# Pick products written as 64 adjacent PSUM columns, read with a step by ScalarE

## The chip, the core and the metric

The kernel runs on one core of one Trainium2 chip. The metric is the device time of one execution in microseconds (us), as the median of several runs. Its profile comes from one further execution.

## What is computed

Sixteen batches of 256 tokens, each token a row of 256 numbers, pass through a cross attention and then through a feed-forward layer that picks experts:

```
x = x + _L0_xattn_ref(_layernorm(x), ctx_1024, ctx_1024, w_q, w_k, w_v, 1)
x = x + _L0_ffn_ref(_layernorm(x), w_q, keys, expert_down, expert_up, norm_w)

xn = _rmsnorm(x, norm_w)
q = (xn @ w_q.T).reshape(b, t, H, 2, DK)
sim1 = jnp.einsum('bthd,hkd->bthk', q[..., 0, :], keys[:, :, 0, :])
sim2 = jnp.einsum('bthd,hkd->bthk', q[..., 1, :], keys[:, :, 1, :])
...
fs, pk = jax.lax.top_k(all_sc, K)
fi = jnp.take_along_axis(all_idx, pk, axis=-1)
wd = expert_down[fi]
wu = expert_up[fi]
hidden = jax.nn.gelu(jnp.einsum('btd,bthkd->bthk', xn, wd), approximate=False)
hidden = hidden * jax.nn.relu(fs)
return jnp.einsum('bthk,bthkd->btd', hidden, wu)
```

There are 8 heads of 64 keys on each of two sides, 8 picks a head, so 64 picks a token among 4096 experts.

## The kernel before

The kernel gathers no expert. Instead it computes the products of every token with all 4096 experts, multiplies them by a score table S that is zero wherever an expert was not picked, and multiplies the result by all rows of expert_up. The 4096 experts are 32 tiles (NE) of 128, taken in 16 slots a batch (SLOTS, two tiles a slot). All float32 factors of these products are split into f16 parts.

The loop over `it` is a pipeline of four stages, which all run in the same 16 slots: "front" (attention, normalisation and similarities of batch it), "pick" (from similarities to S for batch it-1), "dense" (products with expert_down for batch it-2) and "tail" (the last products with expert_up for batch it-3). Each engine has its own program, written out slot by slot; the order on an engine is that order, and engines meet at semaphores. GpSimd works in the setup only, and SyncE's queue carries the loads of x and ctx and the store of the output.

In one slot TensorE does, in this order: 12 dense products of 256 columns (L985) into one of three banks; one product that subtracts the high part (L991); 12 products with up (L967, L969); in slots 7 to 14 (S_AT) a burst of pick products (L1017); and in slots 8 to 11 six similarity products (L1096). Slots 7 and 12 to 14, without similarity products, are short, the others long.

The pick expansion works on 16 tokens (GT) a burst, counted in each 128-token half of the batch. VectorE makes for each of the 16 token positions a one-hot matrix hot_a (L779) and weighted one-hots hot_b (L783, L788): 64 columns, t (2 halves) times j (32 tiles), in a high and a low part. TensorE then does 32 matmuls: for each position i a product of hot_a with each part of hot_b, both summed into the same 64 PSUM columns. Positions 0 to 7 go to one bank (s_ps[0]) and 8 to 15 to another (s_ps[1]); 8 positions times 64 columns fill a bank of 512. ScalarE copies each of the two banks into the score table s_all with a scale (L471 to L475, recorded as L471) and counts s_stored; TensorE's next burst waits for that count, and VectorE's next hot_a for s_filled.

On ScalarE a slot has, in order: two gelus (L436), the low part (L426), the high part (L419, in the slots with a burst ahead of the copies), the two copies (L471) and in slots 8 to 11 a copy of similarities (L413).

Other lines that are read below: L933 makes products of keys in the setup, 64 adjacent columns each, in f32; L1003 turns the picks with f16 transposes of 128 columns, and L458 copies a part of them out of PSUM; L509 copies with a scale from a tile. L855 is VectorE's residual of the attention, and L1036 turns normalised tiles.

Of the kernel before, what the change touches and what calls it, by code (L numbers as in the profile page):

```python
# [6 lines left out]
def cross_attention_and_expert_ffn(  # L7
# [30 lines left out]
    ACT = mybir.ActivationFunctionType  # L38
# [4 lines left out]
    NT = NTOK // P  # L43
# [5 lines left out]
    NE = NEXP // P  # L49
# [4 lines left out]
    HG = GT // 2  # L54
# [26 lines left out]
    with es:  # L81

        def sb(name, shape, dt=F32):
            return es.enter_context(nc.sbuf_tensor(name, shape, dt))
# [51 lines left out]
        hot_a = sb("hot_a", [P, 2, GT, P], F16)  # L136

        hot_b = sb("hot_b", [P, 2, GT, 2, NT * NE], F16)
# [38 lines left out]
        s_ps = bank[4:6]  # L177
# [81 lines left out]
        def after(eng, semaphore, count):  # L259

            if isinstance(count, int) and count <= 0:
                return
            eng.wait_ge(semaphore, count)
# [36 lines left out]
        def lagged(stages, k, lag):  # L300

            return "dense" in stages if k >= lag else "tail" in stages
# [103 lines left out]
        def _(act):  # L406
# [22 lines left out]
            def body(it, stages):  # L429
                for k in range(SLOTS):  # L430
                    n = (it - 2) * NPAIR + k
                    if "dense" in stages:
                        act.wait_ge(h_filled, n + 1)
                        for e in range(2):
                            tile = h_ps[n % HBUF][:, e * NTOK : (e + 1) * NTOK]
                            g = nc.scalar.activation(tile, tile, ACT.Gelu,  # L436
                                                     scale=gelu_scale[:, 2 * k + e : 2 * k + e + 1])
# [9 lines left out]
                    if "pick" in stages:  # L447
                        b = it - 1
                        if k == TURN_AT:
                            act.wait_ge(picks_turned, b + 1)  # L450
                            after(act, hot_ready, b * NG)
                            turned = s_ps[0][:].bitcast(F16)
                            nc.scalar.activation(
                                codes_t[:].rearrange("p q t e -> p (q t) e"),
                                turned[:, 0 : 2 * P].unsqueeze(2).to_broadcast([P, 2 * P, 2]), ACT.Copy)
                            for t in range(NT):
                                rows = slice(t * NPICK, (t + 1) * NPICK)
                                w = nc.scalar.activation(  # L458
                                    weights_t[rows, :, :, t, :],
                                    turned[rows, 2 * P : 4 * P].rearrange("p (q t) -> p t q", q=2).unsqueeze(  # L460
                                        3).to_broadcast([NPICK, P, 2, 2]), ACT.Copy)
                            w.then_inc(picks_t_ready, 1)
                        if k in S_AT:
                            g = S_AT.index(k)
                            if g == 0:
                                after(act, w_ready, (b - 1) * NPAIR)
                            act.wait_ge(s_filled, b * NG + g + 1)
                            tiles = s_all[:, (it + 1) % 2].rearrange("p j (t n) -> p t j n", t=NT)
                            for half in range(2):
                                at = g * GT + half * HG  # L470
                                s = nc.scalar.activation(  # L471
                                    tiles[:, :, :, at : at + HG],
                                    s_ps[half][:].rearrange("p (t j n) -> p t j n", t=NT, n=HG), ACT.Copy,
                                    scale=s_scale[:, 0:1])
                            s.then_inc(s_stored, 1)  # L475
                    if "front" in stages:
# [37 lines left out]
                        if 8 <= k < 12:  # L514
                            i = k - 8
# [6 lines left out]
                    if isinstance(it, int) and it == 1 and UP_AT <= k < UP_AT + NG:  # L522

                        i = k - UP_AT
# [4 lines left out]
            def experts(it):  # L529
# [4 lines left out]
                for q in range(NE // 4 + 1):  # L534
# [4 lines left out]
                    if q > 0:  # L539
                        for a in range(ND):  # L540
# [3 lines left out]
                                                 ACT.Copy).then_inc(down_hi_ready, 1)  # L544

            passes(act, body, experts)


# [350 lines left out]
        def _(pe):  # L899
            mm, turn = nc.tensor.matmul, nc.tensor.transpose  # L900
# [3 lines left out]
            for w in range(2):  # L904
                for a in range(ND):
                    for c in range(ND):
                        t = turn(bank[w][:, c * D + a * P : c * D + (a + 1) * P], attn_in[:, w, a, c * P : (c + 1) * P],
                                 ident[:])
            t.then_inc(attn_turned, 1)
            pe.wait_ge(attn_t_ready, 2)  # L910
            for a in range(ND):
                for c in range(ND):
                    t = mm(bank[2][:, a * D : (a + 1) * D], attn_t[:, 0, c, a * P : (a + 1) * P], attn_t[:, 1, c, :],
                           start=(c == 0), stop=(c == ND - 1))
# [58 lines left out]
            def body(it, stages):  # L973
                for k in range(SLOTS):
                    n = (it - 2) * NPAIR + k
                    if "dense" in stages:

                        if k == 0:
                            pe.wait_ge(z_lo_ready, it - 1)
                        after(pe, w_lo_ready, n - HBUF + 1)  # L980
                        for e in range(2):
                            j = 2 * k + e
                            terms = [(gp, zp, a) for gp, a in ((0, 0), (0, 1), (1, 0), (1, 1)) for zp in range(2 - gp)]
                            for i, (gp, zp, a) in enumerate(terms):
                                h = mm(h_ps[n % HBUF][:, e * NTOK : (e + 1) * NTOK], down_t[:, gp, a, j * P : (j + 1) * P],  # L985
                                       z16[:, (it + 1) % 3, zp, a, :], start=(e == 0 and i == 0),
                                       stop=(i == len(terms) - 1), skip_group_check=True)
                        h.then_inc(h_filled, 1)
                    if lagged(stages, k, LOW_LAG):
                        pe.wait_ge(w_hi_ready, n - LOW_LAG + 1)  # L990
                        mm(h_ps[(n - LOW_LAG) % HBUF][:], minus16[:],  # L991
                           w_hi[:, (n - LOW_LAG) % WBUF].rearrange("p e t -> p (e t)"),
                           start=False, stop=True, skip_group_check=True).then_inc(low_made, 1)
                    if lagged(stages, k, UP_LAG) and k >= S_AT[0]:
                        product_with_up(it, k)
                    if "pick" in stages:
                        b = it - 1
                        if k == TURN_AT:
                            pe.wait_ge(picks_ready, b + 1)
                            after(pe, s_stored, b * NG)  # L1000
                            turned = s_ps[0][:].bitcast(F16)
                            for q in range(4):
                                t = turn(turned[:, q * P : (q + 1) * P], picks[:, q].rearrange("p t k -> p (t k)"),  # L1003
                                         ident16[:])
                            t.then_inc(picks_turned, 1)
                        if k in S_AT:
                            g = S_AT.index(k)
                            pe.wait_ge(hot_ready, b * NG + g + 1)
                            if g == 0:
                                pe.wait_ge(picks_t_ready, b + 1)  # L1010
                            else:
                                pe.wait_ge(s_stored, b * NG + g)
                            for i in range(GT):

                                o = s_ps[i // HG][:].rearrange("p (j t) -> p j t", t=HG)
                                for part in range(2):
                                    m = mm(o[:, :, i % HG], hot_a[:, g % 2, i, :], hot_b[:, g % 2, i, part, :],  # L1017
                                           start=(part == 0), stop=(part == 1))
                            m.then_inc(s_filled, 1)
                    if "front" in stages:  # L1020
                        front(it, k)
                        if isinstance(it, int) and it == 0:
                            keys(k)
                    if lagged(stages, k, UP_LAG) and k < S_AT[0]:
                        product_with_up(it, k)
                    if "front" in stages and k == 6:
                        pe.wait_ge(z_ready, NT * (it + 1))
                        turn_tiles(f_ps[1], normed)
# [4 lines left out]
            def turn_tiles(dst, src):  # L1033
                for a in range(ND):
                    for t in range(NT):
                        m = turn(dst[:, a * NTOK + t * P : a * NTOK + (t + 1) * P], src[:, t, a * P : (a + 1) * P],  # L1036
                                 ident[:])
                fill(m)

            def front(b, k):  # L1040
# [42 lines left out]
                if 8 <= k < 12:  # L1083
# [14 lines left out]
                    fill(m)  # L1098

            passes(pe, body, experts)  # L1100


# [20 lines left out]
```

## Time and profile before

| | us |
|---|---|
| median of 3 runs | 1369.61 |
| range of the runs | 1369.15 to 1370.93 |
| profiled execution | 1369.66 |
| its span | 1367.8 |

The profile page gives busy times by engine, then 40 slices of the span with a digit each, queues, the chain of work that ended last, and the costliest groups of instructions. PE is TensorE, PEld its weight loads, DVE VectorE, ACT ScalarE. PEclk is the granted clock of TensorE. Matmuls are pipelined, so their durations overlap: the time that a matmul costs in a stream is the distance between starts, not its duration, and the recorded ends are modelled.

### The profile page before, as it was taken

The numbers are of one execution on the slowest core, as the hardware profiler recorded it, in microseconds if no ns is written. First come the engines' busy times: TensorE is split into PE (matmuls) and PEld (weight loads), VectorE is DVE, ScalarE is ACT, GpSimd is POOL, SyncE is SP. The second block draws the span as 40 slices with busy tenths as digits, with TensorE's granted clock in tenths as the row PEclk, the third lists the DMA queues.
The fourth block names the chain that finished last, engine by engine and source line by source line (L and its number), as shares of the span: only waits on it lengthen the run. The fifth ranks groups of instructions, "written<-read, shape, count | busy, mean of one in ns | idle before, by whom it ended". The sixth has DMA issues, their size and how long they took to land.

```text
span 1367.8 us, 30673 instructions
## 1 busy us (share of the span) xinstructions
PE 1225.5 (90%) x11816; PEld 1034.9 (76%) x11816; DVE 1125.0 (82%) x4060; ACT 831.3 (61%) x1648; POOL 56.6 (4%) x31
## 2 busy tenths in 40 slices
PE   6045579999999999999999999999999999999998
PEld 5024467878888888878788887878788878877887
DVE  2298999888888899888888889988888888889732
ACT  2044356676666666676666676666766666765665
POOL 1404410000000000000000000000000000000000
PEclk9556689999999999999999999999999999999999
DMA  9800000000000000000000000000000000000000
GB/s 228 152 0 8 8 9 10 1 25 2 24 2 24 2 17 10 2 24 2 24 2 24 1 24 2 17 9 2 24 2 24 2 24 2 9 2 9 2 9 9
DMA packets 25810, 26.47 MB, mean 19 GB/s; under 512 B 1216, under 2 KB 25664, under 8 KB 25664
## 3 DMA queue, kind: packets, MB, share of 16 engines
q1 hardware_dynamic: 25664, 24.52, 7.6%
q8 instruction: 93, 1.52, 0.5%
q14 instruction: 53, 0.43, 0.1%
HBM read 20.32 MB, written 4.19 MB: 18 GB/s over the span
## 4 chain that ended last, share of the span: by engine, by line
PE 68%; DVE 15%; ACT 7%; issue 6%; DMA 2%; SPq 2%; DVEq 0%; ACTq 0%
PE bank L985 20%; PE bank L1017 16%; PE bank L967 12%; PE bank L969 6%; PE bank L1096 5%; PE bank L991 3%; DMA s_all<-in_L_ffn_expert_up 2%; PE bank L1055 2%; SPq L313 2%; PE bank L1036 2%; DVE top_at L686 1%; ACT L436 1%; PE bank L1062 1%; ACT L493 1%; ACT w_lo L426 1%
## 5 line engine op out<-in xcount | busy, mean ns | idle before, releaser
L985 PE MATMUL bank<-z,down_t 128*128 128x256 f16 x3072 | 381.3, 274 | 8.6 <-ACT w_lo L426 8.6
L967 PE MATMUL bank<-up,w_hi 128*128 128x256 f16 x2048 | 350.0, 273 | 2.9 <-DVEq L824 2.9
L985 PEld LDWEIGHTS bank<-z,down_t 128*128 128x128 f16 x3072 | 296.9, 99 | 64.6 <-ACT w_lo L426 15.7
L436 ACT ACTIVATE bank<-bank,gelu_scale 128x256 f32<-128x256 f32 x512 | 208.1, 444 | 182.5 <-PE bank L985 180.1
L471 ACT ACTIVATE s_all<-bank,s_scale 128x512 f32<-128x512 f32 x256 | 162.1, 684 | 195.5 <-PE bank L1017 195.5
L969 PE MATMUL bank<-up,w_lo 128*128 128x256 f16 x1024 | 279.6, 273 | 0.0
L1017 PE MATMUL bank<-hot_b,hot_a 128*128 128x64 f16 x4096 | 256.0, 249 | 15.1 <-DVE hot_b L788 11.8
L1017 PEld LDWEIGHTS bank<-hot_b,hot_a 128*128 128x128 f16 x4096 | 243.6, 125 | 21.9 <-DVE hot_b L788 14.4
L967 PEld LDWEIGHTS bank<-up,w_hi 128*128 128x128 f16 x2048 | 200.5, 98 | 51.1 <-issue 3.2
L802 DVE TENSOR_TENSOR bank<-bank,s_all 128x512 f32<-128x512 f32 x256 | 177.2, 692 | 62.7 <-ACT bank L436 52.9
L779 DVE TENSOR_TENSOR hot_a<-codes_t,col 128x2048 f16<-128x2048 f16 x128 | 157.9, 1234 | 43.5 <-PE bank L1017 42.1
L419 ACT ACTIVATE w_hi<-bank 128x512 f16<-128x512 f32 x256 | 154.8, 605 | 38.3 <-DVE bank L802 36.6
L788 DVE TENSOR_TENSOR hot_b<-hot_j,weights_t 128x2048 f16<-128x2048 f16 x128 | 158.5, 1239 | 4.4
L426 ACT ACTIVATE w_lo<-bank 128x512 f16<-128x512 f32 x256 | 153.0, 598 | 1.0 <-PE bank L991 1.0
L1096 PE MATMUL bank<-keys_q,z 128*128 128x512 f16 x384 | 97.4, 393 | 42.3 <-DVE z L870 42.3
L969 PEld LDWEIGHTS bank<-up,w_lo 128*128 128x128 f16 x1024 | 100.4, 98 | 11.7
L991 PE MATMUL bank<-w_hi,minus 128*128 128x512 f16 x256 | 97.2, 380 | 6.6 <-ACT w_hi L419 5.0
L686 DVE FIND_INDEX8 top_at<-top,sims 128x8 uint16<-128x64 f32 x512 | 100.1, 218 | 0.0
L1096 PEld LDWEIGHTS bank<-keys_q,z 128*128 128x128 f16 x384 | 37.4, 109 | 75.6 <-DVE keys_q L579 42.5
L688 DVE MAX8 top<-sims 128x8 f32<-128x64 f32 x512 | 67.8, 210 | 0.5 <-DVE top_at L686 0.5
L783 DVE TENSOR_TENSOR hot_j<-codes_t,col 128x512 f16<-128x512 f16 x128 | 55.4, 433 | 0.0
L855 DVE SCALAR_TENSOR_TENSOR x<-bank,inv_sum,x_in 128x256 f32<-128x256 f32 x32 | 14.0, 479 | 46.6 <-issue 38.9
(121 smaller groups left out, 1137.4 us busy)
## 6 DMA issues: line engine op xcount, KB each, us to landing
x_in<-in_x SPq DMA_DIRECT2D x16, 256.0 KB, 2.7
q_t<-in_ctx SPq DMA_DIRECT2D x16, 256.0 KB, 2.9
s_all<-in_L_ffn_expert_down SPq DMA_DIRECT2D x2, 2048.0 KB, 22.4
s_all<-in_L_ffn_expert_up SPq DMA_DIRECT2D x2, 2048.0 KB, 32.4
out_dram<-x SPq DMA_DIRECT2D x16, 256.0 KB, 2.2
up<-in_L_ffn_w_q SPq DMA_DIRECT2D x1, 2048.0 KB, 10.8
up<-in_L_ffn_keys SPq DMA_DIRECT2D x2, 256.0 KB, 5.8
up<-in_L_xattn_w_q SPq DMA_DIRECT2D x1, 256.0 KB, 2.8
```

The source lines that it names most:

```text
L419: nc.scalar.activation(w_hi[:, n % WBUF].rearrange("p e t -> p (e t)"), h_ps[n % HBUF][:], ACT.Copy).then_inc(w_hi_ready, 1)
L426: nc.scalar.activation(w_lo[:, n % WBUF].rearrange("p e t -> p (e t)"), h_ps[n % HBUF][:], ACT.Copy).then_inc(w_lo_ready, 1)
L436: g = nc.scalar.activation(tile, tile, ACT.Gelu, scale=gelu_scale[:, 2 * k + e : 2 * k + e + 1])
L471: s = nc.scalar.activation(tiles[:, :, :, at : at + HG], s_ps[half][:].rearrange("p (t j n) -> p t j n", t=NT, n=HG), ACT.Copy, scale=s_sc ...
L779: hot.add(nc.vector.tensor_tensor(hot_a[:, g % 2].rearrange("p t (c e) -> p t c e", e=2), every(0, P), pairs(col[:]).unsqueeze(1).to_broad ...
L788: nc.vector.tensor_tensor(hot_b[:, g % 2].rearrange("p t q (z c) -> p t (q z) c", z=NT), hot_j[:].unsqueeze(2).to_broadcast(runs), weights ...
L802: nc.vector.tensor_tensor(tile, tile, s_all[:, of % 2, 2 * j : 2 * j + 2, :].rearrange("p e t -> p (e t)"), ALU.mult).then_inc(w_ready, 1)
L967: mm(acc[t], w_hi[:, (n - UP_LAG) % WBUF, e, cols], up[:, 2 * j + e, part, :], start=(j == 0 and e == 0 and t == 0 and part == 0), stop=Fa ...
L969: u = mm(acc[t], w_lo[:, (n - UP_LAG) % WBUF, e, cols], up[:, 2 * j + e, 0, :], start=False, stop=last, skip_group_check=True)
L985: h = mm(h_ps[n % HBUF][:, e * NTOK : (e + 1) * NTOK], down_t[:, gp, a, j * P : (j + 1) * P], z16[:, (it + 1) % 3, zp, a, :], start=(e == ...
L1017: m = mm(o[:, :, i % HG], hot_a[:, g % 2, i, :], hot_b[:, g % 2, i, part, :], start=(part == 0), stop=(part == 1))
L1096: m = mm(f_ps[c][:, :], z16[:, b % 3, zp, a, t * P : (t + 1) * P], keys_q[:, kp, a, c * BANK : (c + 1) * BANK], start=(j == 0), stop=(j == ...
```

## The change

In a bank of 512 columns the 64 columns of one token position were columns i, i+8, i+16 and so on (tokens innermost). They become columns 64 i to 64 i + 63 (tokens outermost). ScalarE's copy writes the same places of s_all in the same order; its read, which ran through the bank in order, now jumps 64 columns from one element to the next within each run of eight tokens.

```diff
@@ -470,7 +470,7 @@
                                 at = g * GT + half * HG
                                 s = nc.scalar.activation(
                                     tiles[:, :, :, at : at + HG],
-                                    s_ps[half][:].rearrange("p (t j n) -> p t j n", t=NT, n=HG), ACT.Copy,
+                                    s_ps[half][:].rearrange("p (n t j) -> p t j n", t=NT, n=HG), ACT.Copy,
                                     scale=s_scale[:, 0:1])
                             s.then_inc(s_stored, 1)
                     if "front" in stages:
@@ -1012,9 +1012,9 @@
                                 pe.wait_ge(s_stored, b * NG + g)
                             for i in range(GT):
 
-                                o = s_ps[i // HG][:].rearrange("p (j t) -> p j t", t=HG)
+                                o = s_ps[i // HG][:, i % HG * NT * NE : (i % HG + 1) * NT * NE]
                                 for part in range(2):
-                                    m = mm(o[:, :, i % HG], hot_a[:, g % 2, i, :], hot_b[:, g % 2, i, part, :],
+                                    m = mm(o, hot_a[:, g % 2, i, :], hot_b[:, g % 2, i, part, :],
                                            start=(part == 0), stop=(part == 1))
                             m.then_inc(s_filled, 1)
                     if "front" in stages:
```

## Rows read from the trace of the kernel before

**Rows 1.** The page: TensorE's busy tenths and granted clock in 40 slices.

```profile
PE   6045579999999999999999999999999999999998
...
PEclk9556689999999999999999999999999999999999
```

**Rows 2.** One window: its us; busy us of PE, PEld, DVE, ACT, POOL; clock; DMA.

```profile
599.29:674.89 75.60, 73.54 (x733) 62.70 (x732) 66.90 (x252) 49.87 (x100) 0.00 (x0) 1.00 0.04 12
```

**Rows 3.** Waits of that warm pass: us in total, times, longest us.

```profile
DVE x L855 <- issue: 3.0, 1, 3.0
...
PE bank L1036 <- DVE normed L554: 1.3, 1, 1.3
```

**Rows 4.** The chain of waits in order of time: start us, us, what.

```profile
627.59 1.79 PE bank L1017 x32
629.38 1.31 PE bank L985 x12
```

**Rows 5.** Groups by line, whole span: busy us, mean ns, idle before.

```profile
L1017 PE MATMUL bank<-hot_b,hot_a 128*128 128x64 f16 x4096 | 256.0, 249 | 15.1 <-DVE hot_b L788 11.8 <-ACT s_all L471 3.2
L1017 PEld LDWEIGHTS bank<-hot_b,hot_a 128*128 128x128 f16 x4096 | 243.6, 125 | 21.9 <-DVE hot_b L788 14.4 <-issue 3.5
L436 ACT ACTIVATE bank<-bank,gelu_scale 128x256 f32<-128x256 f32 x512 | 208.1, 444 | 182.5 <-PE bank L985 180.1
L471 ACT ACTIVATE s_all<-bank,s_scale 128x512 f32<-128x512 f32 x256 | 162.1, 684 | 195.5 <-PE bank L1017 195.5
```

**Rows 6.** Timeline of a short slot, from burst to burst.

```profile
627.43 1.95 PE L1017 MATMUL bank<-hot_b,hot_a 128*128 128x64 f16 x32
...
631.46 0.60 ACT L426 ACTIVATE w_lo<-bank 128x512 f16<-128x512 f32 x1
...
632.05 1.95 PE L1017 MATMUL bank<-hot_b,hot_a 128*128 128x64 f16 x32
...
633.81 0.41 PE L985 MATMUL bank<-z,down_t 128*128 128x256 f16 x2
```

**Rows 7.** Opening of a burst, in growing windows: timeline, then groups (mean ns).

```profile
603.76 0.22 PE L1017 MATMUL bank<-hot_b,hot_a 128*128 128x64 f16 x1
603.76 0.28 PE L1017 MATMUL bank<-hot_b,hot_a 128*128 128x64 f16 x2
603.76 0.39 PE L1017 MATMUL bank<-hot_b,hot_a 128*128 128x64 f16 x4
...
L1017 PE MATMUL bank<-hot_b,hot_a 128*128 128x64 f16 x2 | 0.3, 233 | 0.0
L1017 PEld LDWEIGHTS bank<-hot_b,hot_a 128*128 128x128 f16 x1 | 0.1, 98 | 0.0
L1017 PEld LDWEIGHTS bank<-hot_b,hot_a 128*128 128x128 f16 x2 | 0.2, 112 | 0.0
```

**Rows 8.** The same of L933, and its durations min/median/max.

```profile
24.00 0.33 PE L933 MATMUL bank<-up 128*128 128x64 f32 x2
24.00 0.44 PE L933 MATMUL bank<-up 128*128 128x64 f32 x3
...
L933 PE MATMUL bank<-up x64: 219/275/275, 24.0 to 31.0; 128*128 128x64 f32 x64
```

**Rows 9.** L1003 in a warm pass: its four transposes.

```profile
588.59 0.39 PE L1003 MATMUL bank<-ident,picks 128*128 128x128 f16 x4
...
L1003 PE MATMUL bank<-ident,picks x4: 219/219/219, 588.6 to 588.8; 128*128 128x128 f16 x4
```

**Rows 10.** Groups of ScalarE's copies out of PSUM, columns as in rows 5.

```profile
L413 ACT ACTIVATE sims<-bank 128x512 f32<-128x512 f32 x64 | 38.2, 597 | 13.6 <-PE bank L1096 11.8
L458 ACT ACTIVATE weights_t<-bank 64x512 f16<-64x512 f16 x32 | 18.9, 589 | 0.2
L413 ACT ACTIVATE normed<-bank 128x384 f32<-128x384 f32 x16 | 8.0, 500 | 0.5 <-PE bank L1074 0.5
L509 ACT ACTIVATE sims<-bank,w_lo 128x512 f32<-128x512 f32 x4 | 2.4, 688 | 8.7 <-PE bank L933 8.7
```

## The prediction, made before the kernel ran

> **What bounds the kernel now.** I read the page's slices first [rows 1]: the span of 1367.8 us is cut into 40 of 34.2 us, and all but the first six and the last have TensorE busy over 90%, at a clock digit of 9. One pass of the 16-batch loop, from the first burst of pick products in one pass to the first in the next, takes 75.60 us at a granted clock of 1.00 [rows 2]. There are 16 batches; the pick pass of the first falls into the slices with clock digits of 5 to 8 [rows 1], the other 15 are warm. In that pass VectorE is busy 66.90 us and ScalarE 49.87 us, so neither is full. The waits of that pass [rows 3] show where TensorE stood still: 1.3 us for a normalised tile, ahead of which VectorE has a gap of 3.0 us. None of it is at the pick products or waits for their copy. The chain of waits [rows 4] says the same in order of time: burst, dense products, product with up, burst, all on TensorE and without a gap. So a warm pass is as long as TensorE's stream of instructions, and only an instruction that leaves that stream or gets shorter in it can shorten the pass.
>
> The changed product (L1017) is a large part of that stream: 4096 matmuls [rows 5], which is 8 bursts of 32 a pass, each 1.79 us on the chain [rows 4], 14.3 us of a pass's 75.6.
>
> **Part 1, the products' output: 64 adjacent columns where there were 64 columns 8 apart.** No instruction is added or removed. The question is what sets the 1.79 us of 32 pairs (weight load, matmul), that is 56 ns a pair. Two things could: the load of a new 128x128 f16 weight ahead of each matmul, or the stepped write. If the load does, the new write gains nothing. If the write does, a pair falls towards the time of 64 columns.
>
> The opening of a burst separates them [rows 7]. I cut the timeline's window so that it holds one, two and four matmuls. The first alone spans 0.22 us, two span 0.28, four 0.39. The first lasts 0.22 us and the mean of two is 233 ns, so the second lasts about 247, which is also about the group's mean of 249 [rows 5, 7]. So the second starts 0.28 - 0.25 = 0.03 us after the first, and the fourth 0.39 - 0.25 = 0.14 after it: the third and fourth come 0.055 us apart. The first matmul's weight was loaded under the 256-column product ahead of it, so it didn't wait, and it let the next one in after 0.03 us although its output is stepped. From 256 columns in 109 ns (12 of them in 1.31 us [rows 4]) 64 columns are 27 ns. So the stepped write did not hold up the stream there. The weight loads tell the same: the burst's second load takes 98 ns, and with the third the mean of the two is 112, so the third took 126 [rows 7], and the group's mean is 125 [rows 5]. These 27 ns are a wait, and it is the load that waits for the load ahead of it: 56 ns of loading against 27 ns of columns.
>
> The kernel has a control for this, with adjacent output. L933 writes 64 adjacent columns per matmul, a new f32 weight each. Two span 0.33 us, three 0.44, with a least duration of 219 ns (the first) and a median of 275 [rows 8]: the second starts 0.055 us after the first, the third 0.11 us after that. So 64 f32 columns take 0.055 us, as that first distance shows, and the pair still takes 0.11. Adjacent columns did not help: it is bound by its load, in the same two-step pattern, doubled. And transposes of 128 f16 columns with a new f16 weight each (L1003) also come at 0.055 us (0.39 less 0.22, by three), all with the same 219 ns, so without a wait [rows 9]. A load of 0.055 us fits all three.
>
> So a pair stays at 56 ns: 4096 x 0 = 0 us. The bounds of this part: above, nothing in the rows makes adjacent columns dearer than stepped ones, as L933 opens its burst as fast as its columns allow; I take +0. Below, if the load were free, a pair would be 29 ns (the first interval), 27 ns less: 4096 x 0.027 = 110 us on TensorE. That is the rival below, and not part of the likely sum.
>
> A smaller gain may be real: the first matmul of a burst has 219 ns, as much as one of 128 adjacent columns [rows 7, 9], though it has 64 columns, 27 ns, less. If the stepped result lands those 27 ns late, each burst's end comes 27 ns sooner. ScalarE and VectorE then start sooner, not TensorE. In warm passes nobody on the path waits for it. In the first pass, where the clock stands at about half [rows 1], 8 bursts times twice 27 ns is at most 0.4 us. I count 0 and keep -0.4.
>
> On the cachelines of PSUM the Trainium skill (Advanced Engine Details and Errata, section PSUM Cachelines) says that any non-contiguous pattern significantly slows matmuls and that every two consecutive elements should be contiguous. By that rule the change would gain on TensorE, rival A's time in place of the forecast's; the burst's opening speaks against it.
>
> **Part 2, ScalarE's copy: it reads with a step of 64 columns (256 bytes) where it read adjacent ones.** There are 256 of them at 684 ns, 2 a burst [rows 5]. Its write into s_all is the same runs of 8 as before. Is a stepped read dearer? The nearest row is L458: ScalarE reads the turned picks with a step of 128 f16 (also 256 bytes) between neighbours, each value twice, 512 elements in 589 ns; a plain contiguous copy of 512 takes 597 [rows 10]. So a jump of 256 bytes after every second element costs nothing. The 684 ns come from elsewhere: L509, contiguous on both sides but with a scale from a tile, takes 688 [rows 10]. I take +0 for the read. The dear end: each address served at half the pace. From 384 elements in 500 ns and 512 in 597 [rows 10] an element is 0.76 ns, so half pace adds 512 x 0.76 = 0.39 us a copy. The cheap end is 0: a copy is already at the time of L509.
>
> What hides it: in a short slot (4.62 us from 627.43 to 632.05 [rows 6]) ScalarE has 2 copies, 2 gelus, one low and one high part: 2 x 684 + 2 x 444 [rows 5] + 2 x 597 (as plain copies [rows 10]) = 3.45 us, so 1.17 us are free, 0.58 us a copy. The next burst waits for both copies: this burst ends at 629.38 [rows 4], the next starts at 632.05 [rows 6], 2.67 us for 1.37 us of copies. Behind the copies on ScalarE stand the gelu and the low part, which the dense products of the slot after need at 633.81 [rows 6]; the low part ends at 632.06 [rows 6]. With +0.39 a copy it ends at 632.84, still early. So in warm passes half pace costs nothing. In the whole span TensorE waits 3.2 us for the copy [rows 5], none of it in the warm pass that I read, so in the slow first pass; it has 8 bursts, and if half of them wait (a choice, from the bursts of that pass that stand behind VectorE instead, 11.8 us [rows 5]), half pace adds 4 x 2 x 0.39 = 3.1 us. I count 0 and keep +3.1.
>
> **Sum.** Against the profiled execution, 1369.66 us (1367.8 of span, 1.9 around it): +0 on TensorE, +0 on the copies, 1369.7. The median of the runs shown is 1369.61, the same within 0.1, so I forecast 1369.6. With the bounds of unknown costs, -0.4 and +3.1, it is 1369.2 to 1372.7.
>
> **Rivals.**
> A, the stepped write is the limit. Then f16 loads are quick, the 56 ns are 64 columns at half pace, and the pair falls to about 29 ns. TensorE's stream loses 256 x 0.027 = 6.9 us a pass, 75.6 to 68.7. VectorE is busy 66.9 of it and also waits 3.0 us once [rows 2, 3], so it would become the bound near 69.9: 5.7 us x 15 passes = 86 us, about 1284; from 1260 (all of the 110) to 1310. For it: 56 ns is just twice 27 plus a little, and L933, the control, is f32, not f16. Against it: the 0.03 us to the second matmul, and the third load's wait. The Trainium skill (TensorE: Matmul & The Clock Gate, section on weight-path perf modes) has a fast weight load for 128 weights of a type other than f32, which would speak for A; the wait of the third load contradicts it here. I give A 0.11.
>
> B, the read is dear, slower. If each address costs ScalarE about four times its pace, a copy becomes 684 + 3 x 389 = 1851 ns. It decides from 0.58 us of extra per copy (1.27 us a copy), where the short slots' slack is gone. At 1851 ns each of the 4 short slots grows by 2 x (1.17 - 0.58) = 1.2 us, 4.7 us a pass, 15 passes, about +70 us: 1440, and more if the long slots grow too. For it: every element now comes from another place, where L458 takes two from each. Against it: L458 at 589 ns. 0.03.
>
> C, half pace on the read: 1372.7, all of it in the first pass. 0.06.
>
> That the change doesn't do what it says is excluded: both edits name every column of the bank once, and no instruction comes or goes.
>
> **How the numbers follow.** Forecast 0.80 (time 1369.6, from 1367 to 1372), A 0.11, B 0.03, C 0.06. The range leaves out A and B, 0.14: from 1366.5 (the runs' own spread is 1369.15 to 1370.93, and -0.4) to 1374.0 (C with the spread). A measurement of this kernel can tell 0.2%, 2.7 us, from no change. Faster: A, 0.11. Slower: B and C, 0.09. Same: 0.80.
>
> **What would show it.** Right: L1017's 32 matmuls still take 1.79 us on the chain, starts 0.055 us apart, load mean 125 ns; the matmul's mean falls from 249 by up to 27 ns; L471 stays at 684 ns; the pass stays 75.6 us. A: load mean towards 98, interval 0.03, VectorE without idle time. B or C: L471 at 1.07 us or more. The forecast would be wrong if the 0.03 us of the opening is only when the second matmul was handed over, and the write of the first held back everything behind it.

## The result and the profile after

The changed kernel takes 1291.94 us (median of 4 runs, 1291.36 to 1292.14), the kernel before 1369.38 us beside it (4 runs). The ratio is 0.9432, 95% interval 0.9416 to 0.9449: 77 us or 5.7% faster. The forecast was no change. What came is rival A, to which the prediction gave 0.11 and 1284 us.

The page of the changed kernel, its span, slices and chain:

```profile
span 1290.3 us, 30673 instructions
PE 1118.3 (87%) x11816; PEld 925.3 (72%) x11816; DVE 1121.1 (87%) x4060; ACT 829.8 (64%) x1648; POOL 55.0 (4%) x31
PE   7044468999999999999999999999999989998998
PEclk9567679999999999999999999999999999999999
DVE 64%; PE 18%; issue 11%; DMA 3%; SPq 2%; ACT 1%; DVEq 0%; ACTq 0%
```

The last line is the chain by engine. VectorE has 64% of it now. Before, its line read:

```profile
PE 68%; DVE 15%; ACT 7%; issue 6%; DMA 2%; SPq 2%; DVEq 0%; ACTq 0%
```

The groups of the changed kernel that answer to [rows 5]:

```profile
L471 ACT ACTIVATE s_all<-bank,s_scale 128x512 f32<-128x512 f32 x256 | 161.7, 684 | 60.8 <-PE bank L1017 60.1
...
L1017 PE MATMUL bank<-hot_b,hot_a 128*128 128x64 f16 x4096 | 145.2, 196 | 18.7 <-DVE hot_b L788 15.8
...
L1017 PEld LDWEIGHTS bank<-hot_b,hot_a 128*128 128x128 f16 x4096 | 139.7, 100 | 26.0 <-DVE hot_b L788 22.0
```

Three things stand there. ScalarE's copy is at 684 ns as before, so the step in its read costs nothing here. The products' busy time fell from 256.0 to 145.2 us with the same 4096 matmuls: 111 us, where the prediction had priced the rival at 110. And the mean weight load fell from 125 to 100 ns, although no load was touched.

The opening and the whole of a burst in the changed kernel, from the timeline, windows as in [rows 7]:

```profile
510.88 0.19 PE L1017 MATMUL bank<-hot_b,hot_a 128*128 128x64 f16 x1
510.88 0.22 PE L1017 MATMUL bank<-hot_b,hot_a 128*128 128x64 f16 x2
510.88 0.28 PE L1017 MATMUL bank<-hot_b,hot_a 128*128 128x64 f16 x4
...
600.47 1.10 PE L1017 MATMUL bank<-hot_b,hot_a 128*128 128x64 f16 x32
```

A burst less the last matmul's duration, by 31, is the distance between starts: (1.10 - 0.19) / 31 = 0.029 us, where before it was (1.95 - 0.25) / 31 = 0.055 us [rows 6]. The second matmul follows the first after 0.03 us in both kernels; only before did the third need 0.055.

A warm pass, from its first burst to the next pass's, as in [rows 2], and its waits of 1 us and more on TensorE and VectorE, as in [rows 3]:

```profile
602.49:673.09 70.60, 66.71 (x731) 55.85 (x729) 66.57 (x252) 49.75 (x100) 0.00 (x0) 1.00 0.04 13
```

```profile
ACT w_hi L419 <- DVE bank L802: 7.1, 5, 2.3
...
PE bank L1036 <- DVE normed L554: 1.3, 1, 1.3
DVE x L855 <- issue: 1.2, 1, 1.2
PE bank L967 <- DVEq L824: 1.2, 1, 1.2
```

TensorE lost 8 x 32 x 0.027 = 6.9 us a pass, the pass lost 75.60 - 70.60 = 5.0. The rest turned into waits of TensorE for VectorE (L967 waits for the residual step L824, ScalarE's high part waits 7.1 us for VectorE's product L802 against 2.1 us before). VectorE's work is the same as before, 66.57 against 66.90 us. So 14 passes of the loop give some 70 of the 77.5 us by which the span got shorter (1367.8 less 1290.3). The remaining 8 lie ahead of these passes and behind them.

### The profile page after: what moved, and what is told of

The parts are those of the page before. It is cut to its first block, busy times and chain, and to the rows that moved or that the text cites. A ratio compares the mean times of both kernels' runs of the same rounds, so it can differ in the third digit from the quotient of the medians.

```text
span 1290.3 us, 30673 instructions
## 1 busy us (share of the span) xinstructions
PE 1118.3 (87%) x11816; PEld 925.3 (72%) x11816; DVE 1121.1 (87%) x4060; ACT 829.8 (64%) x1648; POOL 55.0 (4%) x31
## 3 DMA queue, kind: packets, MB, share of 16 engines
q8 instruction: 93, 1.52, 0.5%
## 4 chain that ended last, share of the span: by engine, by line
DVE 64%; PE 18%; issue 11%; DMA 3%; SPq 2%; ACT 1%; DVEq 0%; ACTq 0%
DVE hot_a L779 10%; DVE top_at L686 7%; PE bank L985 7%; DVE bank L802 7%; DVE hot_b L788 6%; DVE top L688 5%; PE bank L967 5%; DVE hot_j L712 4%; DVE hot_j L783 4%; DVE hot_a L725 3%; DMA s_all<-in_L_ffn_expert_up 3%; DVE best L704 2%; PE bank L969 2%; DVE stats L639 2%; SPq L313 2%
## 5 line engine op out<-in xcount | busy, mean ns | idle before, releaser
L967 PE MATMUL bank<-up,w_hi 128*128 128x256 f16 x2048 | 349.8, 273 | 19.4 <-DVEq L824 19.4
L967 PEld LDWEIGHTS bank<-up,w_hi 128*128 128x128 f16 x2048 | 199.3, 98 | 70.5 <-issue 24.5
L802 DVE TENSOR_TENSOR bank<-bank,s_all 128x512 f32<-128x512 f32 x256 | 177.2, 692 | 51.9 <-ACT bank L436 42.1
L788 DVE TENSOR_TENSOR hot_b<-hot_j,weights_t 128x2048 f16<-128x2048 f16 x128 | 158.6, 1239 | 4.4
L1017 PE MATMUL bank<-hot_b,hot_a 128*128 128x64 f16 x4096 | 145.2, 196 | 18.7 <-DVE hot_b L788 15.8
L1017 PEld LDWEIGHTS bank<-hot_b,hot_a 128*128 128x128 f16 x4096 | 139.7, 100 | 26.0 <-DVE hot_b L788 22.0
L1096 PEld LDWEIGHTS bank<-keys_q,z 128*128 128x128 f16 x384 | 34.7, 101 | 73.2 <-DVE keys_q L579 39.0
L783 DVE TENSOR_TENSOR hot_j<-codes_t,col 128x512 f16<-128x512 f16 x128 | 61.3, 479 | 0.0
L712 DVE FIND_INDEX8 hot_j<-best,hot_a 128x8 uint16<-128x64 f32 x256 | 50.1, 219 | 0.0
## 6 DMA issues: line engine op xcount, KB each, us to landing
x_in<-in_x SPq DMA_DIRECT2D x16, 256.0 KB, 2.8
q_t<-in_ctx SPq DMA_DIRECT2D x16, 256.0 KB, 3.0
out_dram<-x SPq DMA_DIRECT2D x16, 256.0 KB, 2.2
up<-in_L_ffn_keys SPq DMA_DIRECT2D x2, 256.0 KB, 5.5
up<-in_L_xattn_w_q SPq DMA_DIRECT2D x1, 256.0 KB, 2.9
```

The lines of the kernel that those rows point to most:

```text
L788: nc.vector.tensor_tensor(hot_b[:, g % 2].rearrange("p t q (z c) -> p t (q z) c", z=NT), hot_j[:].unsqueeze(2).to_broadcast(runs), weights ...
L802: nc.vector.tensor_tensor(tile, tile, s_all[:, of % 2, 2 * j : 2 * j + 2, :].rearrange("p e t -> p (e t)"), ALU.mult).then_inc(w_ready, 1)
L967: mm(acc[t], w_hi[:, (n - UP_LAG) % WBUF, e, cols], up[:, 2 * j + e, part, :], start=(j == 0 and e == 0 and t == 0 and part == 0), stop=Fa ...
L1017: m = mm(o, hot_a[:, g % 2, i, :], hot_b[:, g % 2, i, part, :], start=(part == 0), stop=(part == 1))
```

## The experiments

Two theories were tested. **The write**: a matmul whose output steps takes twice the time per column (two cycles of TensorE in place of one), and the f16 load is much quicker. **The load** (the prediction's): the load sets 55 ns a pair and the gain must come from elsewhere. In each diff the lines marked - are those of the kernel that the sentence names.

**e1, the products' half alone.** Against the changed kernel:

```diff
-                                    s_ps[half][:].rearrange("p (n t j) -> p t j n", t=NT, n=HG), ACT.Copy,
+                                    s_ps[half][:].rearrange("p (t j n) -> p t j n", t=NT, n=HG), ACT.Copy,
```

> Only the products' half of the change: 64 adjacent columns per token position, while ScalarE still reads the bank in order, so the scores land in wrong places of s_all and the output is not the reference's. Theory (a stepped write takes 2 array cycles a column, 53 ns for 64 columns, and the f16 load is well under that): bursts of about 0.9 us start to start, the kernel at 1292 us like the changed one, since the read never mattered. Rival (the step in ScalarE's read is what sped things up, or what holds the change back): far from 1292, towards 1369 if the read were the gain, or under 1285 if the stepped read costs.

Measured: 1290.98 us, ratio 0.9421 (0.9394 to 0.9448). The whole gain is the write's.

**e2, ScalarE's half alone.** The same line changed the other way, against the kernel before.

> Only ScalarE's half: it reads with a step of 64 columns, the products still write 8 columns apart; the scores land in wrong places, so the output is not the reference's. Theory: 1369 us, copies at 684 ns, pairs at 56 ns. Rival (the read matters): a time off 1369 by more than 5 us and copies off 684 ns.

Measured: 1369.17 us, ratio 0.9997 (0.9986 to 1.0008). The copy's group:

```profile
L471 ACT ACTIVATE s_all<-bank,s_scale 128x512 f32<-128x512 f32 x256 | 162.1, 684 | 195.0 <-PE bank L1017 195.0
```

The same 684 ns. The prediction's part 2 holds: a step of 256 bytes costs ScalarE's read nothing, whether two elements are taken from each place (L458) or one.

**e3, pairs of columns.** Against the kernel before:

```diff
-                                    tiles[:, :, :, at : at + HG],
-                                    s_ps[half][:].rearrange("p (t j n) -> p t j n", t=NT, n=HG), ACT.Copy,
+                                    tiles[:, :, :, at : at + HG].rearrange("p t (j e) n -> p t j e n", e=2),
+                                    s_ps[half][:].rearrange("p (t j n e) -> p t j e n", t=NT, n=HG, e=2), ACT.Copy,
...
-                                o = s_ps[i // HG][:].rearrange("p (j t) -> p j t", t=HG)
+                                o = s_ps[i // HG][:].rearrange("p (c n e) -> p n c e", n=HG, e=2)
...
-                                    m = mm(o[:, :, i % HG], hot_a[:, g % 2, i, :], hot_b[:, g % 2, i, part, :],
+                                    m = mm(o[:, i % HG], hot_a[:, g % 2, i, :], hot_b[:, g % 2, i, part, :],
```

> Products write runs of 2 adjacent columns, 16 columns apart; ScalarE's read follows, so the computation is whole. If what counts is that every two f32 are adjacent (8 bytes): pairs of load and matmul at 29 ns, 1292 us. If any step costs (only one unbroken run is fast): 56 ns, 1369 us. If the loss is per jump: in between, about 43 ns, 1300 to 1330 us.

Measured: 1292.42 us, ratio 0.9432 (0.9404 to 0.9459), as fast as 64 unbroken columns. A burst of its timeline:

```profile
600.84 1.10 PE L1017 MATMUL bank<-hot_b,hot_a 128*128 128x64 f16 x32
```

So a matmul that jumps 31 times, from one pair of neighbours to the next one 16 columns on, is as fast as an unbroken one.

**e4, every second column.** As e3, but with the bank seen as "p (m c e) -> p m e c" and each product writing o[:, i % HG // 2, i % 2]; the copy's read follows.

> Products write every second column (step 8 bytes), two token positions interleaved; the read follows, the computation is whole. Theory (a column that doesn't share its 8 bytes with the next costs 2 cycles, whatever the step): 56 ns a pair, 1369 us. Rival (the size of the step counts, 32 bytes is too far and 8 bytes is not): near 29 ns and 1292 us.

Measured: 1369.17 us, ratio 0.9996 (0.9984 to 1.0007), bursts as before:

```profile
602.33 1.95 PE L1017 MATMUL bank<-hot_b,hot_a 128*128 128x64 f16 x32
```

A step of 8 bytes costs as much as one of 32, so between these two the size of the step doesn't matter.

**e9, pairs at odd columns.** Seven of eight token positions write pairs of neighbours that start at an odd column; the eighth writes columns 0 and 15 of each block of 16, which are no neighbours. Against the kernel before:

```diff
-                                o = s_ps[i // HG][:].rearrange("p (j t) -> p j t", t=HG)
+                                o = s_ps[i // HG][:].rearrange("p (c s) -> p c s", s=2 * HG)
+                                at = i % HG
+                                cols = slice(2 * at + 1, 2 * at + 3) if at < HG - 1 else slice(0, 2 * HG, 2 * HG - 1)
...
-                                    m = mm(o[:, :, i % HG], hot_a[:, g % 2, i, :], hot_b[:, g % 2, i, part, :],
+                                    m = mm(o[:, :, cols], hot_a[:, g % 2, i, :], hot_b[:, g % 2, i, part, :],
```

> Products write runs of 2 adjacent columns, 16 apart, as in the run with pairs, but each pair begins at an odd column, so its two f32 lie in two different aligned 8-byte words (one token position in eight writes columns 0 and 15 of each block of 16). ScalarE reads in the old order, so the scores land in wrong places and the output is not the reference's. Theory (a cycle writes one aligned 8-byte word): 56 ns a pair of load and matmul, 1369 us. Rival (it is the address step between neighbours, not the word): 29 ns for seven positions of eight, bursts of about 1.0 us and 1293 to 1300 us.

Measured: 1368.82 us, ratio 0.9996 (0.9986 to 1.0006). The burst:

```profile
603.42 1.95 PE L1019 MATMUL bank<-hot_b,hot_a 128*128 128x64 f16 x32
```

All bursts are as slow as with single columns, so adjacent isn't enough. The two columns must share one aligned word of 8 bytes: that is all in which these pairs differ from e3's. With e3 and e4 that fixes the rule for this product.

**e5, fewer columns under the stepped write.** Against the kernel before:

```diff
-                                    m = mm(o[:, :, i % HG], hot_a[:, g % 2, i, :], hot_b[:, g % 2, i, part, :],
+                                    m = mm(o[:, 0 : 64 >> part, i % HG], hot_a[:, g % 2, i, :], hot_b[:, g % 2, i, part, 0 : 64 >> part],
```

> The kernel before, stepped write, but the product with hot_b's low part has only its first 32 of 64 columns (the low part of the second half of the tokens is left out). The weight loads stay as they were. Theory (write-bound, 2 cycles a stepped column): matmuls alternate between 56 and about 29 ns, a burst of 31 distances falls from 1.70 to about 1.32 us, 3 us less of TensorE a pass, and the kernel is near 1369 - 15 x 3 = 1324 us. Rival (the prediction's: the weight load sets the pace, 56 ns): all distances stay 55 to 56 ns, 1369 us.

Measured: 1317.26 us in one run. The opening and a whole burst, and the loads' group (a label of the timeline names the first shape of a row that holds both):

```profile
590.02 0.22 PE L1017 MATMUL bank<-hot_b,hot_a 128*128 128x64 f16 x1
590.02 0.25 PE L1017 MATMUL bank<-hot_b,hot_a 128*128 128x64 f16 x2
590.02 0.30 PE L1017 MATMUL bank<-hot_b,hot_a 128*128 128x64 f16 x3
590.02 0.33 PE L1017 MATMUL bank<-hot_b,hot_a 128*128 128x64 f16 x4
590.02 1.52 PE L1017 MATMUL bank<-hot_b,hot_a 128*128 128x64 f16 x32
...
L1017 PEld LDWEIGHTS bank<-hot_b,hot_a 128*128 128x128 f16 x4096 | 192.0, 112 | 23.4 <-DVE hot_b L788 16.3 <-issue 2.9
```

This run parts the two theories on the kernel's own f16 products. All 4096 loads are still there, and the distance fell to (1.52 - 0.22) / 31 = 0.042 us, 84 ns for a 64-column and a 32-column matmul. A load of 55 ns allows no such pair. Two cycles a column at the full clock of 2.4 GHz give (64 + 32) x 2 / 2.4 = 80 ns. So the load theory is out. The kernel was expected near 1324 us by the write theory and at 1369 by the load theory.

**e10, fewer columns in the changed kernel.** The same edit there, with o[:, 0 : 64 >> part].

> The changed kernel, but the product with hot_b's low part has only 32 of 64 columns (the low part of the second half of the tokens is left out). It measures what a pair costs when the columns don't: if the load of an f16 weight and the issue take under 16 ns, distances alternate 29 and 16 ns and a burst takes 0.70 us; if they take about 25 to 29 ns, distances stay 25 to 29 and the burst 0.84 to 0.90 us. The kernel stays within 1286 to 1292 us either way, VectorE being the bound.

Measured: 1292.53 us in one run. A burst, and its groups by shape:

```profile
601.38 1.02 PE L1017 MATMUL bank<-hot_b,hot_a 128*128 128x64 f16 x32
...
L1017 PEld LDWEIGHTS bank<-hot_b,hot_a 128*128 128x128 f16 x4096 | 130.5, 97 | 26.8 <-DVE hot_b L788 22.2 <-issue 0.6
L1017 PE MATMUL bank<-hot_b,hot_a 128*128 128x32 f16 x2048 | 130.2, 179 | 0.0
```

(1.02 - 0.18) / 31 = 0.027 us. A quarter fewer columns saves only 2 of 29 ns. If the 64-column matmuls keep their 29 ns, those with 32 columns take about 2 x 27 - 29 = 25, and not the half of 29. So something else, the load or the issue, holds a load and a short matmul at 25 to 27 ns, and the changed burst stands close to this floor.

**e6 and e7, less work for VectorE, before and after.** In both kernels:

```diff
+                few = GT if b == 0 else 2
                 hot.add(nc.vector.tensor_tensor(
-                    hot_j[:].rearrange("p t (c e) -> p t c e", e=2), every(1, NE),
-                    pairs(col[:, 0:NE]).unsqueeze(1).to_broadcast([P, GT, NE // 2, 2]), ALU.is_equal))
+                    hot_j[:, 0:few].rearrange("p t (c e) -> p t c e", e=2), every(1, NE)[:, 0:few],
+                    pairs(col[:, 0:NE]).unsqueeze(1).to_broadcast([P, few, NE // 2, 2]), ALU.is_equal))
```

> The kernel before, with VectorE's comparison for hot_j cut to 2 of its 16 tokens from the second batch on (the other tokens keep stale marks, so the picks are wrong): some 0.36 us less of VectorE in each of 8 groups a pass, 2.9 us of 75.6. Theory (TensorE's stream is the bound before): 1369 us within 3. Rival (VectorE shares the bound already): a gain of up to 15 x 2.9 = 43 us.

> The same cut of VectorE's work (hot_j for 2 of 16 tokens from the second batch on) in the changed kernel. Theory (VectorE took over as the bound and keeps 70.6 us of a pass where TensorE needs 68.7): the gain is between the 1.9 us a pass that separates the two engines and the 2.9 us cut: 28 to 43 us, so 1249 to 1264. Rival (something else holds the changed kernel, the copies on ScalarE or the hand-overs): 1285 to 1292.

Measured: e6 1368.72 us, ratio 0.9994 (0.9983 to 1.0005); e7 1268.07 us, ratio to the kernel before 0.9262 (0.9235 to 0.9289), 24 us under the changed kernel. The time of e7 lies above the expected 1249 to 1264 us. The cut was smaller than expected, since the small comparison still takes 183 ns where the full one had a mean of 433 before: about 2 us a pass in place of 2.9. A pass of e7, window from burst to burst, then its group and its chain by engine:

```profile
631.88:700.64 68.76, 66.52 (x731) 55.95 (x729) 64.69 (x252) 50.16 (x101) 0.00 (x0) 1.00 0.04 13
```

```profile
L784 DVE TENSOR_TENSOR hot_j<-codes_t,col 128x64 f16<-128x64 f16 x120 | 22.0, 183 | 0.0
```

```profile
PE 56%; DVE 32%; issue 6%; DMA 3%; SPq 2%; ACT 2%; DVEq 0%; ACTq 0%
```

The same cut is worth nothing before and nearly all of itself after: VectorE's busy time of a pass fell from 66.57 to 64.69 us, by 1.88, and the pass from 70.60 to 68.76, by 1.84. The chain then goes back to TensorE, and 68.76 is what the prediction's rival A had for TensorE's stream alone, 75.6 - 6.9 = 68.7. So VectorE was not the bound before, and is by about 1.9 us a pass now.

**e8, half the products in the changed kernel.**

```diff
-                                for part in range(2):
+                                for part in range(1):
                                     m = mm(o, hot_a[:, g % 2, i, :], hot_b[:, g % 2, i, part, :],
-                                           start=(part == 0), stop=(part == 1))
+                                           start=(part == 0), stop=(part == 0))
```

> The changed kernel without the product of hot_b's low part (16 matmuls a burst in place of 32; the weights' low parts are left out): 16 x 29 ns x 8 = 3.7 us less of TensorE's stream a pass. Theory (VectorE is the bound): at most a tenth of the 56 us that it would be on TensorE's path, so 1284 to 1292. Rival (TensorE still sets the pass, only with more waits): near 1292 - 56 = 1236.

Measured: 1290.59 us, ratio to the kernel before 0.9426 (0.9399 to 0.9454). Two passes of it, from first burst to first burst:

```profile
433.22:503.83 70.61, 63.78 (x603) 51.70 (x602) 66.55 (x252) 48.80 (x100) 0.00 (x0) 1.00 0.04 13
...
574.86:646.01 71.15, 65.51 (x603) 52.30 (x602) 66.56 (x252) 48.70 (x101) 0.00 (x0) 0.98 0.04 12
```

Half of the changed products could go and only 1.4 us would be gained. At a granted clock of 1.00 a pass takes 70.61 us, as in the changed kernel, though TensorE is busy 2.9 us less in it; other passes have a clock of 0.98 and are longer. TensorE is no longer what a burst costs.

**e11 and e12, GpSimd takes a share of hot_b.** A way to relieve VectorE in the changed kernel that computes all: VectorE makes tokens 0 to 11 (e12: 0 to 13) of each group, GpSimd the rest, with a semaphore of its own (shared), for which TensorE, VectorE and ScalarE wait where they waited for hot_ready. GpSimd's last setup steps, the low parts of up, were put between its first shares. weigh(engine, g, a, z) is the former product for tokens a to z - 1. The core of the diff:

```diff
-                    [P, GT, 2 * NT, NE // 2, 2]), ALU.mult).then_inc(hot_ready, 1)
+                weigh(nc.vector, g, 0, GT - SHARE).then_inc(hot_ready, 1)
...
+            up_low(0)
+            up_low(1)
+            for n in range(NBATCH * NG):
+                g = n % NG
+                if g == 0:
+                    pool.wait_ge(picks_t_ready, n // NG + 1)
+                pool.wait_ge(dve_hot, 2 * (n + 1))
+                weigh(nc.gpsimd, g, GT - SHARE, GT).then_inc(shared, 1)
+                if n + 2 < NG:
+                    up_low(n + 2)
```

> An attempt to go past the changed kernel: GpSimd, idle in the loop, makes 4 of the 16 tokens of hot_b (the whole computation is kept), so VectorE's 1239 ns falls to about 970 ns, 2.2 us less a pass. Theory (VectorE is the bound, TensorE next at 68.7 us a pass): if GpSimd's share of 512 elements takes no longer than VectorE's part and doesn't slow VectorE, 15 x 1.9 = 28 us less, about 1264. Rival (GpSimd's part ends after VectorE's or slows VectorE's f16 operations): no gain or a loss, 1285 to 1330.

> GpSimd makes 2 of the 16 tokens of hot_b in place of 4 (the whole computation is kept). With 4 its 512 elements took 1774 ns against about 970 on VectorE, and the kernel got slower than the changed one. Theory (VectorE the bound, GpSimd's part late): with 256 elements it takes about 0.9 to 1.0 us, no longer than VectorE's 1.1 us, and VectorE has about 0.14 us less per group, 8 x 0.14 x 15 = 17 us: 1275 to 1285. Rival (GpSimd slows VectorE, or comes late still): 1290 or more.

Measured: e11 1304.23 us, ratio to the kernel before 0.9526 (0.951 to 0.9541); e12 1298.63 us, 0.9486 (0.9469 to 0.9503). Both are slower than the changed kernel. The two halves of hot_b in e11:

```profile
L312 POOL TENSOR_TENSOR hot_b<-hot_j,weights_t 128x512 f16<-128x512 f16 x128 | 227.1, 1774 | 828.5 <-DVE hot_j L808 828.5
...
L312 DVE TENSOR_TENSOR hot_b<-hot_j,weights_t 128x1536 f16<-128x1536 f16 x128 | 122.6, 958 | 4.4
L808 DVE TENSOR_TENSOR hot_j<-codes_t,col 128x512 f16<-128x512 f16 x128 | 53.3, 416 | 27.3 <-POOL hot_b L312 27.3
```

And in e12:

```profile
L312 POOL TENSOR_TENSOR hot_b<-hot_j,weights_t 128x256 f16<-128x256 f16 x128 | 188.4, 1472 | 862.1 <-DVE hot_j L808 862.1
...
L312 DVE TENSOR_TENSOR hot_b<-hot_j,weights_t 128x1792 f16<-128x1792 f16 x128 | 139.7, 1092 | 4.4
```

All of the loss lies in the first pass of the loop. From the first burst of a pass to the first of the next, the first pass of the changed kernel and of e11:

```profile
145.34:219.57 74.23, 50.22 (x491) 38.16 (x492) 70.25 (x240) 39.81 (x70) 14.71 (x6) 0.81 0.03 8
...
146.17:238.28 92.11, 53.41 (x491) 39.97 (x492) 59.47 (x241) 40.51 (x71) 22.30 (x14) 0.73 0.03 7
```

The first pass of e11 is 17.9 us longer, that of e12 with 88.89 us 14.7. Two waits in that of e11 tell why:

```profile
POOL up L412 <- ACT up L550: 32.6, 6, 6.2
DVE hot_j L808 <- POOL hot_b L312: 27.3, 6, 5.7
```

Each share stands behind one of the setup steps of GpSimd (L412), which waits for ScalarE, and VectorE waits for the share. The 27.3 us are all that VectorE waits for GpSimd in the whole span (the group of L808 above), so none of it is left in the warm passes. Those are shorter than the 70.60 us of the changed kernel, in e11 and then e12:

```profile
589.10:659.21 70.11, 66.70 (x729) 55.90 (x730) 66.06 (x252) 49.70 (x100) 14.48 (x8) 1.00 0.04 13
...
583.79:653.74 69.95, 66.69 (x729) 55.93 (x730) 65.90 (x253) 49.84 (x100) 12.11 (x8) 1.00 0.04 13
```

So the share itself gains 0.5 and 0.65 us a pass, and what cost more than that is the place of the setup steps. A run with the shares and without these steps between them was not made.

The gain is still far below the 8 x 0.28 = 2.2 us by which VectorE's part of hot_b got shorter in e11. That part isn't slowed (958 ns for 1536 elements, on the line to 1239 for 2048), but what VectorE does after it is, while GpSimd is still at work:

```profile
603.55 1.22 DVE L803 TENSOR_TENSOR hot_a<-codes_t,col 128x2048 f16<-128x2048 f16 x1
...
605.19 1.82 POOL L312 TENSOR_TENSOR hot_b<-hot_j,weights_t 128x512 f16<-128x512 f16 x1 [5.12 <-DVE hot_j L808]
...
606.62 1.47 DVE L803 TENSOR_TENSOR hot_a<-codes_t,col 128x2048 f16<-128x2048 f16 x1
```

The same product hot_a takes 1.22 us alone and 1.47 when it starts under GpSimd's share. VectorE's busy time of a pass fell by 0.51 us in e11, by 0.67 in e12 and by 1.88 in e7; the pass fell by 0.49, 0.65 and 1.84. In all three the pass follows VectorE's work, which is once more the sign that VectorE bounds the changed kernel. The expectation for e12 had scaled GpSimd's time with the elements, which was wrong by half a microsecond.

## Why the prediction was wrong, point by point

**What bounds the kernel** held: TensorE's stream set the pass (e6: VectorE's work was free before), and the bursts were 14.3 us of it.

**Part 1 failed, at the step that chose between load and write.** Three arguments stood there.

- *The first distance of 0.03 us.* It was read as the stepped write letting the next matmul in. The failure that the prediction named at its end is what happened. In the changed kernel the first distance is again 0.03 us, with all later ones like it; in e5 the distance after a 64-column matmul is 0.03 us and after a 32-column one about 0.055 (its opening spans 0.22, 0.25, 0.30 and 0.33 us, with 0.22 for each matmul). Since the longer matmul can't be the one with fewer columns, a recorded start here is a handover, one matmul ahead of the work. Only the sum over many starts tells the rate.
- *The load's 27 ns of waiting.* It was put down to the load ahead. With the same loads the load's mean is 125 ns before, 112 in e5 and 100 after; it follows the time that the matmuls take. So the load waited for the matmuls, not for the load ahead of it.
- *The control L933.* Its columns don't set its 0.11 us: a matmul of 256 f32 columns (L1068, 8 of them below) comes every (1.89 - 0.38) / 7 = 0.216 us, so 64 take about 0.054. But its weights are f32. e5 and e10 show that an f16 load fits into a pair of 27 ns, a quarter of the 0.11 us of L933. The transposes L1003 at 0.055 us fitted the load theory only because 128 columns take 53 ns themselves. The prediction noted that its control was f32 and gave that too little weight.

```profile
655.38 1.89 PE L1068 MATMUL bank<-wv,ctx_t 128*128 128x256 f32 x8
```

A fourth row had the answer. The first matmul of a burst took 219 ns, as long as one of 128 adjacent columns [rows 7, 9]; after the change it takes 0.19 us. The prediction saw those 27 ns and priced them as latency at the burst's end, a most of 0.4 us, though a write that takes 27 ns longer each time can also be what each pair waits for: 4096 x 27 ns = 111 us of TensorE.

So the term that failed is Part 1's 4096 x 0 = 0 us, which came out as 4096 x 27 ns.

**Part 2 held**: 684 ns, +0 (e2). Part 1's small bound of -0.4 us took the clock of the first pass for about half, where the granted clock of that pass was 0.85; no more than those tenths hung on it.

**Rival A** was the outcome, and its working was nearly right: 111 us of TensorE where it had 110, VectorE as the next bound, a pass near 69.9 where 70.60 came, 1284 where 1291.94 came. The term that was short is VectorE's idle time: the rival left it 3.0 us a pass, and it is 70.60 - 66.57 = 4.0. Rivals B and C did not come. The range was too narrow for a case with a chance of 0.11 that stood on a control of another type.

The Trainium skill (Advanced Engine Details and Errata, section PSUM Cachelines) has cachelines of 8 bytes and asks that every two consecutive elements be contiguous. The prediction set the rule aside for the burst's opening; e3 at 1292.42 us and e4 at 1369.17 agree with it, and e9 at 1368.82 shows that the two must be the halves of one 8-byte word. The page's other sentence, that any non-contiguous pattern is slow, is not so here: e3 jumps 31 times in a matmul at full pace. The fast weight load for 128 weights of a type other than f32, which the Trainium skill has (TensorE: Matmul & The Clock Gate, weight-path perf modes) and which the prediction took as contradicted, fits e10's 27 ns a pair beside L933's 0.11 us.

## What to carry to other kernels

Lay out a matmul's output so that each two consecutive f32 columns fill one aligned word of 8 bytes; put the step in the read of ScalarE, where it cost nothing (684 ns a copy with and without it). To decide whether load, columns or write set the pace of short matmuls, take the distance over a whole burst and vary the columns alone; don't read one recorded start, and take a control of the same type. When the bound engine gets faster, price the next one before counting the gain: here VectorE kept 1.9 of 6.9 us a pass. When an attempt is slower, compare it stage by stage before giving up on its idea: e11 and e12 lost in one pass what they gained, and more, and were faster in all later ones.

## What the runs showed of the hardware

- A stepped f32 output, with steps of 2 or 8 columns, takes 0.055 us for 64 columns at the granted clock of 1.00; an adjacent one, or aligned pairs 16 columns apart, 0.029 us.
- Pairs that straddle two aligned words are as slow as single columns (e9).
- A pair of f16 load and matmul, with 64 and 32 adjacent columns in turn, takes 0.027 us on average (e10). What sets that floor, the load or the issue, was not tried.
- ScalarE's copy of 512 f32 columns out of PSUM takes 684 ns whether its read steps by 256 bytes or not (before, e2).
- GpSimd's f16 product of 512 elements a partition takes a mean of 1774 ns and one of 256 takes 1472 (e11, e12), against 958 ns for VectorE's 1536. Directly behind another of its instructions it was much shorter, 1.04 us for 512:

```profile
159.66 2.12 POOL L412 TENSOR_TENSOR up<-s_all,up 128x1024 f16<-128x1024 f32 x1 [6.18 <-ACT up L550]
161.73 1.04 POOL L312 TENSOR_TENSOR hot_b<-hot_j,weights_t 128x512 f16<-128x512 f16 x1
```

- VectorE's f16 product of 2048 elements a partition takes 1.22 us alone and 1.47 when GpSimd is at work as it starts (e11). Its product hot_b ran beside GpSimd at its own pace.
